# Tail of a graph and expert kernel: tiles kept out of the last 15 steps, the last slot's stages moved together, the second product one place later

### What is the reference?

```python
# x (6250, 256); 100000 edges src -> dst, sorted by dst; E = 8 experts, K = 2
def gnn(h, src, dst, W, b):
    msg_sum = segment_sum(h[src], dst, 6250)
    deg = segment_sum(ones, dst, 6250)
    agg = msg_sum / maximum(deg, 1)[:, None]
    return concatenate([h, agg], 1) @ W.T + b
def ffn(x):
    xn = layernorm(x) * gamma + beta
    top_vals, top_idx = top_k(xn @ Wr + br, 2)
    w = softmax(top_vals)                  # spread over the 8 experts: w_full
    return sum(w_full[..., e] * (gelu(xn @ W1[e] + b1[e]) @ W2[e] + b2[e]) for e in range(8))
x = x + gnn(layernorm(x), src, dst, gnn_W, gnn_b)
x = x + ffn(layernorm(x))
```

### What was edited?

It has three parts. No tile may begin at a t from 815 to 829: the tiles numbered 77, 78 and 79, which began at 817, 823 and 829, now begin at 830, 833 and 836, and those behind them follow every 3 places. The last slot's stages stand closer together: its choice is at 835 (it was 845), its list at 838 (852), and its two scatters into the queue stand at 838 and 839 (852 and 853), before the sends of tiles 77 and later. In the tail a tile's second product stands 7 places behind its begin (it was 6). Beside that, the choice of every other batch comes one place earlier, its places three behind the choice (four before), and its list right behind the places (three places behind them before). The two scatters of slot 47 move from 837 to 833, before the sends of tiles 75 and 76 at 834 and 836, which they followed.

```diff
--- before.py
+++ after.py
@@ -90,6 +90,7 @@
     BANKS = 3
     YB = 7
     AHEAD = 15
+    CLEAR = 15
     FETCH = 6
     PACE = 6
 
@@ -318,6 +319,10 @@
 
         return [r for r in range(NT) if upto(r + 1) - 1 == t]
 
+    def behind(t, n, late):
+
+        return [r for r in ends(t - n) if r < NT - 1] + [r for r in ends(t - late) if r == NT - 1]
+
     def gathered(t):
 
         return t - SHARED if t >= BOTH else t // 2 if t % 2 == 0 else None
@@ -331,13 +336,13 @@
 
     GROUPS = [g for b, (lo, hi) in enumerate(BATCHES) for g in ((b, lo, hi - 1), (b, hi - 1, hi)) if g[1] < g[2]]
 
-    def closes(t):
-
-        return [g for g, (_, _, hi) in enumerate(GROUPS) if upto(hi) - 1 == t]
+    def closes(t, n, late):
+
+        return [g for g, (_, _, hi) in enumerate(GROUPS) if upto(hi) - 1 == t - (n if hi < NT else late)]
 
     def logits_at(t):
 
-        return [r for _, lo, hi in GROUPS for r in range(lo, hi) if upto(hi) - 1 + 13 + 2 * (r - lo) == t]
+        return [r for _, lo, hi in GROUPS for r in range(lo, hi) if upto(hi) - 1 + (13 + 2 * (r - lo) if hi < NT else 5) == t]
 
     def size(b):
         return BATCHES[b][1] - BATCHES[b][0]
@@ -346,21 +351,22 @@
 
         return upto(BATCHES[b][1]) - 1 + n
 
-    CHOICE = [after(b, 16) for b in range(NB)]
+    CHOICE = [after(b, 15) for b in range(NB - 1)] + [after(NB - 1, 6)]
     RANKS = [t + 2 for t in CHOICE]
-    PLACES = [t + 4 for t in CHOICE]
-    LISTS = [t + 7 for t in CHOICE]
-    SCATTER = [t + AHEAD if t + AHEAD < STEPS else max(t + 3, STEPS) for t in PLACES]
+    PLACES = [t + 3 for t in CHOICE[:-1]] + [CHOICE[-1] + 2]
+    LISTS = [t + 1 for t in PLACES]
+    SCATTER = [t + AHEAD + 2 for t in PLACES]
+    SCATTER = [t if t < STEPS else max(p + 1, STEPS) for t, p in zip(SCATTER, PLACES)]
     begin_at = []
     for b in range(NB):
         t = SCATTER[b] + 2 * size(b) + 7 if SCATTER[b] < STEPS else max(PLACES[b] + 8, STEPS + 5)
         for j in range(UPTO[b], UPTO[b + 1]):
             if begin_at:
                 t = max(t, begin_at[-1] + (PACE if begin_at[-1] + PACE < STEPS else 3))
-            begin_at.append(t)
+            begin_at.append(STEPS if STEPS - CLEAR <= t < STEPS else t)
     y_at = []
     for t in begin_at:
-        y_at.append(max(t + (9 if t < STEPS else 6), y_at[-1] + 1 if y_at else 0))
+        y_at.append(max(t + (9 if t < STEPS else 7), y_at[-1] + 1 if y_at else 0))
     SENT_AT = []
     for t in y_at:
         SENT_AT.append(t + 4 + AHEAD if t + 4 + AHEAD < STEPS else max(t + 5, STEPS + 4, SENT_AT[-1] + 2))
@@ -483,7 +489,7 @@
                 row = sp.value_load(base_row[0:1, r:r + 1], min_val=0, max_val=(NT - 1) * P)
                 sp.dma_start(own[:, 0, :], h_rows[ds(row, P), :]).then_inc(s_own, 16)
                 sp.dma_start(own[:, 1, :], x_rows[ds(row, P), :]).then_inc(s_own, 16)
-            for r in ends(t - 9):
+            for r in behind(t, 9, 3):
                 x1_up.wait(sp, r)
                 row = sp.value_load(base_row[0:1, r:r + 1], min_val=0, max_val=(NT - 1) * P)
                 b = next(b for b in range(NB) if r < BATCHES[b][1])
@@ -539,10 +545,10 @@
     def scalar_stream():
         expert = {}
         for t in range(END):
-            for r in ends(t - 1):
+            for r in behind(t, 1, 1):
                 deg_up.wait(act, r)
                 agg_up.up(act.activation(acc[:, r, 0:D], acc[:, r, 0:D], ACT.Identity, scale=rdeg[:, r:r + 1]))
-            for r in ends(t - 4):
+            for r in behind(t, 4, 1):
                 pair_up.wait(act, r)
                 prod_up.wait(act, r - 1)
                 pair_cp.up(act.copy(pair_t[:, :], PAIR[:, :]))
@@ -553,12 +559,12 @@
                 for c in range(DC):
                     i = act.activation(w1_sb[:, (t - 169) // 3, c, :], w1_sb[:, (t - 169) // 3, c, :], ACT.Identity, scale=gam[:, c:c + 1])
                 w1_up.up(i)
-            for g in closes(t - 10):
+            for g in closes(t, 10, 2):
                 b, lo, hi = GROUPS[g]
                 cols = slice(lo - BATCHES[b][0], hi - BATCHES[b][0])
                 var_up.wait(act, g)
                 sd_up.up(act.activation(sd2[:, cols], u1[:, cols], ACT.Sqrt))
-            for g in closes(t - 12):
+            for g in closes(t, 12, 2):
                 b, lo, hi = GROUPS[g]
                 rr_up.wait(act, g)
                 if b >= 2:
@@ -734,7 +740,7 @@
                     hot_up.wait(pe, 2 * r + (k == HALF))
                 added.wait(pe, t - BANKS)
                 summed.up(pe.matmul(STEP_BANKS[t % BANKS][:, 0:GW], hot[:, k, :], rows, start=True, stop=True))
-            for r in ends(t - 3):
+            for r in behind(t, 3, 1):
                 agg_up.wait(pe, r)
                 pe.wait_ge(s_own, 32 * (r + 1))
                 x1_up.wait(pe, r - 1)
@@ -743,7 +749,7 @@
                 for c in range(DC):
                     i = pe.transpose(PAIR[:, D + c * P:D + (c + 1) * P], acc[:, r, c * P:(c + 1) * P], ident[:, :])
                 pair_up.up(i)
-            for r in ends(t - 6):
+            for r in behind(t, 6, 2):
                 pair_cp.wait(pe, r)
                 for c in range(2 * DC):
                     pe.matmul(PAIR[:, 0:D], pair_t[:, c * P:(c + 1) * P], wgt[:, c, :], start=(c == 0), stop=False)
@@ -1086,19 +1092,19 @@
                 added.wait(dve, t)
                 d_own.then(dve.tensor_scalar(rdeg[:, r:r + 1], acc[:, r, D:GW], 1.0, None, ALU.max))
                 deg_up.up(dve.reciprocal(rdeg[:, r:r + 1], rdeg[:, r:r + 1]))
-            for r in ends(t - 8):
+            for r in behind(t, 8, 2):
                 prod_up.wait(dve, r)
                 dve.wait_ge(s_own, 32 * (r + 1))
                 x1_up.up(dve.tensor_tensor(acc[:, r, 0:D], PAIR[:, 0:D], own[:, 1, :], ALU.add))
                 x1_up.wait(dve, r)
                 d_own.then(dve.bn_stats(stats[:, 0, :], acc[:, r, 0:D]))
                 d_own.then(dve.bn_aggr(mv[:, r, :], stats[:, 0, :]))
-            for g in closes(t - 9):
+            for g in closes(t, 9, 2):
                 b, lo, hi = GROUPS[g]
                 cols, var = slice(lo - BATCHES[b][0], hi - BATCHES[b][0]), mv[:, lo:hi, 1]
                 d_own.then(dve.tensor_scalar(u1[:, cols], var, EPS, EPS, ALU.add, ALU.mult))
                 var_up.up(dve.tensor_tensor(u1[:, cols], u1[:, cols], var, ALU.add))
-            for g in closes(t - 11):
+            for g in closes(t, 11, 2):
                 b, lo, hi = GROUPS[g]
                 cols = slice(lo - BATCHES[b][0], hi - BATCHES[b][0])
                 sd_up.wait(dve, g)
```

### Where does the old version spend its time?

The page is one execution under the profiler, slowest core; times in us unless marked ns, Lnnn a source line. Parts: engine busy times, 40 slices in busy tenths (PEclk is TensorE's granted clock), DMA queues, the critical chain, the costliest instruction groups (busy, mean ns, idle before and its releaser), DMA issues.

```text
span 1468.5 us, 22976 instructions
## 1 busy us (share of the span) xinstructions
PE 1154.8 (79%) x5570; PEld 881.0 (60%) x5570; DVE 766.6 (52%) x2642; ACT 501.5 (34%) x1088; POOL 1076.8 (73%) x1032
## 2 busy tenths in 40 slices
PE   3277898779767987697979768888897978878895
PEld 2234535547535776376768547656776766656795
DVE  7666645645553555346446534644646465554321
ACT  3500004103202442144335215324353444345574
POOL 2477777677777777777777777777777777773677
PEclk9999998889877999789999869989998988988998
DMA  9943665344444554445455454545454454453444
GB/s 333 300 138 105 227 199 168 115 129 124 120 127 129 135 122 123 120 124 135 123 134 120 120 129 123 130 116 137 123 131 122 120 130 125 120 126 92 70 70 44
DMA packets 125080, 197.46 MB, mean 134 GB/s; under 512 B 23954, under 2 KB 94023, under 8 KB 124711
## 3 DMA queue, kind: packets, MB, share of 16 engines
q0 software_dynamic: 63088, 130.30, 36.4%
q1 hardware_dynamic: 59417, 64.89, 14.0%
q10 hardware_dynamic: 2446, 0.80, 0.2%
HBM read 153.82 MB, written 49.27 MB: 138 GB/s over the span
## 4 chain that ended last, share of the span: by engine, by line
PE 49%; issue 13%; POOL 13%; DVE 12%; DMA 7%; ACT 4%; DVEq 2%; ACTq 0%; POOLq 0%; SPq 0%
PE psum L736 17%; PE psum L805 11%; PE psum L830 9%; POOL work L629 7%; DMA work<-h_rows,srcs 4%; PE psum L749 4%; DVE acc L1082 3%; POOL queue L638 3%; POOL out_dram L649 2%; PE psum L750 2%; POOL out_dram L657 1%; PE psum L784 1%; ACT region L534 1%; PE psum L817 1%; PE psum L761 1%
## 5 line engine op out<-in xcount | busy, mean ns | idle before, releaser
L629 POOL DMA_INDIRECT work<-h_rows,srcs x719 | 687.9, 957 | 220.4 <-issue 178.6
L1082 DVE TENSOR_TENSOR acc<-acc,psum 128x257 f32 x830 | 349.5, 421 | 509.7 <-PE psum L736 458.4
L736 PE MATMUL psum<-work 128*128 128x257 f32 x1438 | 468.3, 443 | 140.5 <-DMA work<-h_rows,srcs 70.8
L736 PEld LDWEIGHTS psum<-work 128*128 128x128 f32 x1438 | 270.8, 212 | 256.7 <-DMA work<-h_rows,srcs 123.1
L805 PEld LDWEIGHTS psum<-expert_buf 128*128 128x128 f32 x1680 | 227.2, 212 | 12.6 <-ACT expert_buf L589 5.2
L805 PE MATMUL psum<-expert_buf 128*128 128x128 f32 x1680 | 231.1, 297 | 3.0 <-ACT expert_buf L591 1.4
L830 PE MATMUL psum<-region,expert_buf 128*128 x840 | 202.1, 384 | 3.0 <-ACT expert_buf L591 3.0
L597 ACT ACTIVATE expert_buf<-psum,b_col 128x128 f32<-128x128 f32 x420 | 120.1, 370 | 204.4 <-PE psum L805 201.7
L830 PEld LDWEIGHTS psum<-region,expert_buf 128*128 128x128 f32 x840 | 154.8, 194 | 22.0 <-issue 4.6
L971 DVE TENSOR_TENSOR work<-psum,rel 128x1152 f32<-128x1152 f32 x98 | 126.3, 1289 | 50.6 <-PE psum L736 32.1
L649 POOL DMA_INDIRECT out_dram<-expert_buf,tok_idx x75 | 121.8, 1623 | 22.9 <-issue 20.7
(11 more groups left out here) (245 smaller groups left out, 914.6 us busy)
## 6 DMA issues: line engine op xcount, KB each, us to landing
expert_buf<-queue SPq DMA_DIRECT2D x105, 130.0 KB, 2.7
work<-h_rows,srcs POOLq DMA_INDIRECT x719, 2.8
region<-in_L_ffn_W_dram SPq DMA_DIRECT2D x16, 512.0 KB, 6.4
h_rows<-region SPq DMA_DIRECT2D x7, 896.0 KB, 9.0
own<-h_rows SPq DMA_DIRECT2D x49, 128.0 KB
own<-x_rows SPq DMA_DIRECT2D x49, 128.0 KB
out_dram<-acc SPq DMA_DIRECT2D x49, 128.0 KB, 2.8
region<-in_x_dram SPq DMA_DIRECT2D x6, 896.0 KB, 11.8
```

The source lines that it names most:

```text
L629: pool.indirect_dma_start(place_of(g)[:, 0:D], None, h_rows, bass.IndirectOffsetOnAxis(srcs[:, cell_of:cell_of + 1], 0)).then_inc(got[g % ...
L736: summed.up(pe.matmul(STEP_BANKS[t % BANKS][:, 0:GW], hot[:, k, :], rows, start=True, stop=True))
L1082: added.up(dve.tensor_tensor(sums, sums, STEP_BANKS[t % BANKS][:, 0:GW], ALU.add))
```

### How long did it take before?

| | |
|---|---|
| median of 3 runs | 1471.27 us |
| the profiled execution, its own time | 1469.85 us |
| its span in the profile | 1468.5 us |
| TensorE (PE) busy | 1154.8 us, 79% |
| VectorE (DVE) busy | 766.6 us, 52% |
| ScalarE (ACT) busy | 501.5 us, 34% |
| GpSimd (POOL) busy | 1076.8 us, 73% |
| mean granted TensorE clock | 0.904 |

### What was predicted before the run?

GpSimd's sends bound the tail: steps end near 1322.5, 29 us later tile 77's send starts near 1351.5, 116.7 us behind it the span ends near 1468.2, plus 1 us for a ragged start: 1470 us predicted, range 1464 to 1477.

### What happened to the run time?

The kernel after took 1462.29 us (median of 5 runs, 1461.84 to 1464.04) against 1469.39 us for the kernel before (5 runs, 1468.11 to 1472.08). In the profiled execution (1462.29 us, span 1461.0 us) busy times hardly differ from before: PE 1152.3 us, DVE 766.3, ACT 499.8, POOL 1076.0.

A forecast was written before the change was run, and what follows sets the result against it.

The forecast's parts named there:

- the end of the steps, "near 1322.5": TensorE's steps ahead of the tail: they end near 1322.5 us instead of about 1330.4, from about 8 us less work.
- Tiles taken out of the steps win 8 us of TensorE: Last steps: two first products (3.6, 2 us), a second one (2.2) and three pairs of transposes go, about 8 us.
- 29 us from there to tile 77's send: Steps' end to tile 77's send: last slot's stages and slot 47's places and list, 11 + 7 + 6 + 5 us.
- The change can win those 7 us: GpSimd's tail: queue scatters and waits between sends take 7 us, 123.8 us against 116.7 needed from tile 77's send.
- The way to a slower time, a low TensorE clock among the last slot's stages,: TensorE among the hops: products take 3.6 us instead of 2, tile 77 sent near 1358, about 1476 us; slower: chance 0.32.

### Why was the prediction wrong?

The main cause of the gain is the routing part: choice, places and lists of the batches other than the last, moved by one to four places. Put alone on the kernel before it took 1457.17 us against 1472.99, a ratio of 0.9888 (0.9871 to 0.9904), so it is worth 15.8 us. The parts that were meant for the tail, alone, made the kernel 11.3 us slower (1484.31 us, ratio 1.0083). The whole change won 7.7 us on that chip, and not the 4.5 us that are left of the two: the parts depend on each other. Four times of the profiled executions show where each part acts (us; tile 77's send is the first of 28 tiles that GpSimd sends in the tail):

| kernel | steps end | tile 77's send | span ends | behind the send |
|---|---|---|---|---|
| before | 1330.9 | 1344.7 | 1468.5 | 123.8 |
| routing part alone | 1318.9 | 1334.7 | 1459.7 | 125.0 |
| parts of the tail alone | 1323.9 | 1361.9 | 1479.8 | 117.9 |
| whole change | 1312.8 | 1343.5 | 1461.0 | 117.5 |
| whole change, last slot's stages back in their places | 1312.3 | 1332.5 | 1457.5 | 125.0 |

The last slot's stages put together win 6 to 8 us behind the send, and pay for it with a send that starts 9 to 11 us later.

- **The failed step: the end of the steps, "near 1322.5".** The forecast took 8 us of TensorE's work, the products and transposes of the tiles taken out, from the old end of the steps. It came at 1312.8 us. The forecast gave no price at all to the routing part, which alone moved that end by 12 us. That part acts twice. Once near 280 us, where GpSimd waited 4.78 us for the first batch's places and now waits 0.70; a gather ahead of it waited 1.31 us in place of 0.30, so 3.1 us are won there, and GpSimd has no slack behind it. At the last gather the kernel after was 4.2 us ahead, but in a second profile of it the lead was 2.6 and in one of the routing part alone 1.3, which no run explains. Put back alone, this wait cost 3 to 4 us (ratio 0.9970 against 0.9942 to 0.9951). And once in the last steps, where the last add ended 20 us behind the last gather and with the routing part alone 9 us: there VectorE's list of 4.3 us ran while TensorE had products to do (it then waited 0.20 us for VectorE, against 5.05 before). With the parts of the tail alone the steps ended at 1323.9, so the forecast had the size of that term right, and left out the other.
- **"Tiles taken out of the steps win 8 us of TensorE".** With the routing part in place they win nothing that can be measured: with the tiles allowed there again the kernel took 1462.99 us (ratio 0.9937, against 0.9951 and 0.9942 for the whole change), and the steps ended 2 us later. With the old places of the lists they did move that end, from 1330.5 to 1323.5 us (start of the last add), but the time did not follow.
- **"29 us from there to tile 77's send".** It was 30.7, but the size was luck. Mean, product and layer norm of the last slot took 9.3 us (forecast 11), slot 47's places and list 6.0 (7), the last choice, ranks and places 4.9 (6), and the rest up to the send 10.5 (5). In that rest the forecast let the last list and tile 77's result come last. The result was ready at 1338.9 us; what came last were the pad rows, for which GpSimd's first scatter of the last slot waited 6.7 us, until 1340.95, with the second scatter and then the send at 1343.53 behind it. With the parts of the tail alone that wait was 20.9 us. It was missed. ScalarE's last step for tile 77 in the kernel after:

```profile
1338.37 0.53 ACT L607 ACTIVATE expert_buf<-expert_buf,wcol 128x256 f32<-128x256 f32 x1
```

- **"The change can win those 7 us" between the sends.** It won 6.3 (117.5 us instead of 123.8 behind the start of tile 77's send). The sends took 4.15 us a tile, against a forecast of 4.13, and they did bound the end: TensorE's last product ended 24.5 us ahead of the span's end. Against the kernel before, tile 77's send did not start later, as forecast, but 1.2 us earlier, as the steps ended 18 us earlier. But that the stages put together delay this send by more than they win behind it is right: with the last slot's stages put back in their old places the kernel took 1458.41 us (ratio 0.9906, 0.9883 to 0.9928), 5 to 7 us faster than the whole change, and tile 77 was sent at 1332.5 instead of 1343.5.
- **The way to a slower time, a low TensorE clock among the last slot's stages,** came about in part, and did not cost what was feared. The granted clock was 0.50, its lower level (1.2 GHz), from 1315 to 1319 us and from 1327 to 1331, and 1.00 from 1320 to 1326 and from 1334 on. Two products ran low, and cost some 3.7 us more than at the upper level: the last slot's product with gnn_W took 3.77 us (1.89 for slot 47's in the kernel with the routing part alone) and one first product 3.76 (the others near 2). Tile 77 was sent 8 us ahead of the forecast all the same, and from 1345 to 1400 us TensorE was busy without a break at a granted clock of 1.00. Timeline of PE in the kernel after:

```profile
1315.60 3.77 PE L755 MATMUL psum<-wgt,pair_t 128*128 128x256 f32 x8 [0.25 <-ACT pair_t L554]
...
1327.61 3.76 PE L811 MATMUL psum<-expert_buf 128*128 128x128 f32 x16
```

GpSimd takes its instructions strictly in program order: in the kernel after it stood still from 1334.2 to 1340.95 at a scatter, and tile 77's send, whose result was ready at 1338.9, came at 1343.53. The Trainium skill says so of this engine ("Perfetto Trace Analysis", section "Per-engine timelines": "ACT/DVE/GPSIMD are strict FIFO"), and the trace agrees. So a scatter placed ahead of the sends holds them back until what it needs is there.

What stays open: within the routing part the runs separate the first batch's wait from the rest, but not the choice's place from the list's, nor from slot 47's two scatters, which went ahead of the sends of tiles 75 and 76 with them. That the list's place shortened the last steps is a reading of the traces. Of the 11 us by which the last add came closer to the last gather, TensorE's waits for VectorE account for an estimated 4.4 us (6.8 us from 1284 to 1332 us in the kernel before, 2.4 from 1284 to 1320 with the routing part alone). The clock accounts for some 3.4: from 1284 to 1310 us it was granted at 0.87 before and at 0.97 with the routing part alone, and two products that took 3.62 us each took 1.89 and 1.95. Whether the clock fell because of the lists' places was not tried. Nor was it tried whether the stages put together and the pad rows explain all 8 us between the routing part alone and the whole change; by the ratios, the run with the last slot's stages put back shows 5 to 7 us of it.

### What carries over to other kernels?

Price every line of a diff, also the ones that its description leaves out: here shifts by one to four places in lists of constants were worth twice the change's whole gain. In a kernel of fixed program orders ask of each long block of one engine what its neighbours have to do in that time, and put it where they have work of their own. Parts of a change that share one order are to be run together and apart: here they came to 4.5 us by their sum and to 7.7 in fact. And before a stage is moved ahead of other work on the engine that bounds the end, look up all that it waits for, the writes of pad rows too.

### What did the runs show of the hardware?

GpSimd's gathers of 128 rows follow each other at 0.95 us of work and 0.30 us of gap through all steps, and in the kernel after time won near 280 us was for the most part still there at 1306: against the kernel before, one profile was 3.6 us ahead at 280 us and 4.2 at the last gather, another 4.0 and 2.6. A send of half a tile takes it 1.56 us, but its profile row does not hold the transfer: in the kernel after GpSimd waited 9.9 us in 13 places for earlier sends to land. The Trainium skill states that such a row ends when the descriptors are made and not when the data have moved ("Perfetto Trace Analysis", section "Summary: the profiler window per engine type"); these waits agree with it. The eight pad writes, 260 KB each, took the sync engine 5.05 us to issue with the parts of the tail alone, the last landed 5.07 us behind the start of its issue, and GpSimd's scatter started 0.8 us behind that; in the kernel after their issue took 5.92 us.
